# Token attention: the low parts of the Q and K projections move from VectorE to GpSimd, from a second copy by ScalarE

**Trace summary.** One profiled execution on the slowest core, in us unless ns is written; L12 is line 12 of the kernel. 1 busy time (PEld: TensorE's weight loads), 2 busy tenths in 40 slices (PEclk: granted clock), 3 DMA queues, 4 the chain that ended last, 5 costly groups with the idle time before them and its releaser, 6 DMA issues. The chain is left out here.

```text
span 3003.5 us, 48858 instructions
## 1 busy us (share of the span) xinstructions
PE 2730.6 (91%) x15596; PEld 1756.3 (58%) x15596; DVE 1973.4 (66%) x3677; ACT 1421.6 (47%) x2181; POOL 273.5 (9%) x306
## 2 busy tenths in 40 slices
PE   5887878679999999999999999999999986999999
PEld 5777758435455455455555555455555455888887
DVE  4444351457677677677677677677677646788887
ACT  2262351424444445455455455454454444555555
POOL 1001010300000000000000000000000001212122
PEclk9978889769999999999999999999999986999999
DMA  3341330510010000000000000000000000000000
GB/s 121 88 61 37 74 57 5 175 67 3 12 14 3 12 13 3 12 13 3 12 13 3 12 13 3 12 14 3 12 12 1 1 1 1 5 7 3 7 3 8
DMA packets 111395, 69.15 MB, mean 23 GB/s; under 512 B 79896, under 2 KB 105048, under 8 KB 110208
## 3 DMA queue, kind: packets, MB, share of 16 engines
q1 hardware_dynamic: 108608, 55.30, 8.2%
q0 software_dynamic: 2304, 10.77, 2.2%
q10 hardware_dynamic: 288, 0.48, 0.0%
HBM read 45.16 MB, written 22.10 MB: 22 GB/s over the span
## 5 line engine op out<-in xcount | busy, mean ns | idle before, releaser
L1491 ACT ACTIVATE a_p<-a_s,a_bias_s 128x768 f32<-128x768 f32 (+1 forms) x912 | 743.4, 864 | 779.5 <-DVE a_s L1528 707.7
L1559 DVE TENSOR_REDUCE a_tm<-a_m 128x6 f32<-128x768 f32 x864 | 826.7, 957 | 184.6 <-PE a_m L1359 168.1
L1385 PE MATMUL a_o<-a_p,a_v 128*64 128x384 f32 x3456 | 664.9, 501 | 0.0
L1370 PE MATMUL a_s<-a_q_hh,a_k_hl 128*128 128x384 f32 x1728 | 436.6, 362 | 26.8 <-ACT a_p L1491 20.9
L1359 PE MATMUL a_m<-a_k_hl,a_q_hh 64*128 64x384 f32 x1728 | 349.9, 401 | 63.3 <-DVE a_tm L1559 40.8
L1370 PEld LDWEIGHTS a_s<-a_q_hh,a_k_hl 128*128 128x128 f32 x1728 | 285.9, 189 | 125.3 <-ACT a_p L1491 101.6
L1359 PEld LDWEIGHTS a_m<-a_k_hl,a_q_hh 64*128 64x128 f32 x1728 | 164.4, 186 | 331.6 <-DVE a_tm L1559 300.8
L1385 PEld LDWEIGHTS a_o<-a_p,a_v 128*64 128x64 f32 x3456 | 205.7, 136 | 251.2 <-issue 248.2
L1375 PE MATMUL a_s<-a_q_lm,a_k_hl 64*128 64x384 f32 x1728 | 281.6, 395 | 0.0
L1340 POOL TENSOR_TENSOR tok<-tok,a_ho 128x384 f32<-128x384 f32 x96 | 96.3, 1003 | 1759.0 <-DVE a_ho L1596 1759.0
L1528 DVE SCALAR_TENSOR_TENSOR a_s<-a_bias_s,a_s 128x155 f32<-128x155 f32 (+2 forms) x448 | 159.5, 359 | 117.8 <-PE a_s L1375 116.0
(11 more groups left out here) (234 smaller groups left out, 3803.8 us busy)
## 6 DMA issues: line engine op xcount, KB each, us to landing
n_k<-qk_store SPq DMA_DIRECT2D x36, 192.0 KB, 6.1
n_q<-qk_store POOLq DMA_DIRECT2D x36, 192.0 KB, 8.8
v_store<-v_sb SPq DMA_DIRECT2D x6, 1152.0 KB, 5.1
a_v<-v_store SPq DMA_DIRECT2D x16, 432.0 KB, 4.6
e_wf<-w SPq DMA_DIRECT2D x3, 1536.0 KB, 10.1
a_q_lm<-max_store SPq DMA_DIRECT2D x192, 1.5 KB
t<-x SPq DMA_DIRECT2D x2, 1152.0 KB, 7.5
qk_store<-c_k_hi SPq DMA_DIRECT2D x12, 192.0 KB, 1.9
```

The lines of the kernel that those rows point to most:

```text
L1370: pe.matmul(s_ps[:, 2 * (g % 2) + k, 0:BAND], k_hl[a][:, tile(KEY_PAIRS[c][j][k])], q_hh[a][:, chunk(c)], start=True, stop=False)
L1385: mm = pe.matmul(o_ps[k * HALF:(k + 1) * HALF, 0, 0:BAND], vh[a][:, KEY_PAIRS[c][j][k], :], probs[:, 2 * ring(a, g) + k, :], start=(j == 0 ...
L1491: ins = act.activation(probs[:, 2 * ring(a, g) + first:2 * ring(a, g) + last, :], s_ps[:, 2 * (g % 2) + first:2 * (g % 2) + last, 0:BAND], ...
L1559: dve.tensor_reduce(to, m_ps[:, :, 0:BAND].rearrange("p b (t x) -> p b t x", x=TILE), AX.X, ALU.max).then_inc(s["max_read"], 1)
```

**Starting point.**

- median of 3 runs: 3003.53 us (3000.48 to 3011.07)
- the profiled execution's own time: 3005.31 us
- its span in the profile: 3003.5 us
- PE busy: 2730.6 us (91%)
- DVE busy: 1973.4 us (66%)
- ACT busy: 1421.6 us (47%)
- POOL busy: 273.5 us (9%)

**Reference program.**

```python
    x = x + _L0_conv_ref(_gn(x), ...)
    t = _to_tokens(x)                       # 2 images x 2304 tokens x 128
    t = t + _L1_attn_ref(_ln_t(t), ...)     # the change lies here
    t = t + _L1_ffn_ref(_ln_t(t), ...)

def _L1_attn_ref(hidden_states, wq, wk, wv, wo, rel_bias):   # 8 heads of 48
    q = shape(hidden_states @ wq)
    k = shape(hidden_states @ wk)
    v = shape(hidden_states @ wv)
    scores = jnp.einsum('bhqd,bhkd->bhqk', q, k)
    scores = scores + compute_bias(rel_bias, S, S)
    attn = jax.nn.softmax(scores.astype(jnp.float32), axis=-1).astype(scores.dtype)
    out = jnp.einsum('bhqk,bhkd->bhqd', attn, v)
    return out.transpose(0, 2, 1, 3).reshape(B, S, N_HEADS * D_KV) @ wo
```

**Change tried.** ScalarE makes, behind the high part, a plain copy of the PSUM bank into a new SBUF buffer `proj_f` (one buffer of 128x384), and the bank is free after that copy (`proj_kept`). GpSimd subtracts the high part from this copy and writes the low part; for K it does so in two operations of 64 partitions, of which the second waits for the first. ScalarE waits with its next copy until GpSimd has read the last one. VectorE no longer takes part in a projection.

```diff
@@ attention_stage
+        proj_f = sb("a_pf", [P, BAND], F32, ctx)
...
+            def split_proj(m, b, i):                       # GpSimd
+                which, c = PROJ[i]
+                pool.wait_ge(s["proj_kept"], 2 * BANDS * m + i + 1)
+                if which:
+                    tiles = lambda buf: buf.rearrange("p (t x) -> p t x", x=TILE)
+                    for part in range(2):
+                        low = rows(1 - part)
+                        mine = slice((CT * c + part) % 2, CT, 2)
+                        to = tiles(k_hl[b][low, chunk(c)])[:, mine, :]
+                        ins = pool.tensor_tensor(to, tiles(proj_f[low, :])[:, mine, :], to.bitcast(F32), ALU.subtract)
+                        if not part:
+                            ins.then_inc(s["half_lo"], 1)
+                            pool.wait_ge(s["half_lo"], BANDS * m + c + 1)
+                else:
+                    ins = pool.tensor_tensor(q_lm[b][:, chunk(c)], proj_f[:, :], q_hh[b][:, chunk(c)].bitcast(F32),
+                                            ALU.subtract)
+                ins.then_inc(s["proj_lo"], 1)
...
             def step(n, m, m_next, a):                     # GpSimd
-                for c in range(BANDS):
-                    if has_before(n, c):
+                b = 1 - a
+                for i in sets(n):
+                    c, j = divmod(i, SPC)
+                    if j == OUT and has_before(n, c):
...
+                        pool.wait_ge(s["proj_lo"], proj_done(n, m, i))
...
+                    if m is not None and i in PROJ_SET:
+                        p = PROJ_SET.index(i)
+                        if n is not None:
+                            pool.wait_ge(s["added"], BANDS * n + c + (j >= OUT))
+                        if p or left_over(m):
+                            pool.wait_ge(s["proj_lo"], 2 * BANDS * m + p)
+                        split_proj(m, b, p)
...
@@ TensorE: what must be done before the bank is written again
-                    free.append((s["proj_lo"], 2 * BANDS * n + 2 * BANDS))
+                    free.append((s["proj_kept"], 2 * BANDS * n + 2 * BANDS))
...
-                        take((s["proj_lo"], 2 * BANDS * m + p + 1))
+                        take((s["proj_kept"], 2 * BANDS * m + p + 1))
...
@@ ScalarE: project, behind the high part
+                if i or not isinstance(m, int) or m:
+                    act.wait_ge(s["proj_lo"], 2 * BANDS * m + i)
+                act.activation(proj_f[:, :], misc_cols(), ACT.Copy).then_inc(s["proj_kept"], 1)
...
@@ VectorE
-            def split_proj(m, b, i):
-                which, c = PROJ[i]
-                dve.wait_ge(s["proj_hi"], 2 * BANDS * m + i + 1)
-                if which:
...
-                        ins = dve.tensor_tensor(to, tiles(misc[low, 0, 0:BAND])[:, mine, :], to.bitcast(F32), ALU.subtract)
-                else:
-                    ins = dve.tensor_tensor(q_lm[b][:, chunk(c)], misc_cols(), q_hh[b][:, chunk(c)].bitcast(F32),
-                                            ALU.subtract)
-                ins.then_inc(s["proj_lo"], 1)
...
-                    if m is not None and i in PROJ_SET:
-                        split_proj(m, b, PROJ_SET.index(i))
```

More of the change, by code:

```diff
@@ L1162, in attention_stage @@
         s_ps, o_ps, m_ps, misc = psum("a_s", 4), psum("a_o", 1), psum("a_m", 2), psum("a_x", 1)
-        names = ("qk_in", "qk_hi", "qk_lo", "proj", "proj_hi", "proj_lo", "max", "max_near", "max_read", "sided",
+        names = ("qk_in", "qk_hi", "qk_lo", "proj", "proj_hi", "proj_kept", "half_lo", "proj_lo", "max", "max_near", "max_read", "sided",
                  "max_col", "turned", "row_in", "scores", "near", "exp", "weighted", "kept", "z", "recip", "out", "added", "ready")
@@ L1331, in _, with proj_done @@
             pool.sem_inc(s["added"], 1)
+            def split_proj(m, b, i):
[15 more added lines that the diff above has]
+                ins.then_inc(s["proj_lo"], 1)
+            def proj_done(n, m, i):
+                if m is None:
+                    return 2 * BANDS * N
+                return 2 * BANDS * m + sum(k < i for k in PROJ_SET)
             def step(n, m, m_next, a):
-                for c in range(BANDS):
-                    if has_before(n, c):
+                b = 1 - a
+                for i in sets(n):
+                    c, j = divmod(i, SPC)
+                    if j == OUT and has_before(n, c):
                         pn, pc = chunk_before(n, c)
```

**After the run.** New time over old: 0.9932, so faster.

The changed kernel takes 2984.16 us (median of 5 runs, 2977.57 to 2988.21) against 3003.53 us (median of 5, 3000.48 to 3011.07): ratio 0.9932, 95% interval 0.9911 to 0.9952 (the ratios in this text are taken over all runs and are not the quotient of the two medians). The profiled execution took 2988.21 us, its span is 2986.4 us.

The account below looks back on a forecast made before the run. TensorE was taken to bound the attention stage, so work off VectorE pays only where TensorE waits for it. 3003.5 - 14 (reduction waits) - 5 (start) + 1 (copies) = 2985.5 us, range 2969 to 3006 us.

Parts of the forecast that it names:

- the steady part: Half heads with projections: TensorE's 0.9 us wait for the reduction, queued behind VectorE's splits, nearly all goes; 16 heads, 14 us.
- the start: Start of the attention stage, maxima and projections alone: the split sits directly in the chain; 12 x 0.4 us = 5 us saved.
- 1 us of cost: ScalarE's added copies fall into the 1.0 to 1.1 us it idled between a projection and the next exponential; 1 us booked.
- The other side of the prediction: Copies ahead of exponentials delay each of 192 next scores by 0.1 us net: about 3022 us; slower by over 0.3%: 0.12.
- the bank's release: PSUM bank of a projection: freed by ScalarE's copy instead of VectorE's subtraction, no later; no gain booked.
- GpSimd as able to hold its share: GpSimd, nearly idle, takes over the splits; a 128x384 operation at 1003 ns; no cost booked.

**Why the prediction was right.**

**The outcome and its cause.** The kernel went from 3003.53 to 2984.16 us, 19.4 us less, with an interval of 14.4 to 26.7 us; 2985.5 us had been predicted. The main cause is VectorE's in-order queue: the split of each projection (the subtraction that makes its low part) waited there for ScalarE's high part and stood ahead of the near term (the near bias added to the scores) and the reduction of the maxima, which TensorE waits for. With the splits left out altogether for 14 of the 16 heads, with no copy and no split on GpSimd, the kernel took 2987.59 us, 16.9 us less than before, and the four sets of a head's 30 (a set is the work on one or two pairs of key tiles) that had got shorter had the lengths of the changed kernel within 0.014 us. With operations of the splits' shapes back in VectorE's queue, on constants, and all else as in the changed kernel, it took 3026.24 us. With the splits themselves back there, taken from ScalarE's copy, it took 3056.27 us. In both the bank was freed by ScalarE's copy, as in the changed kernel. Both are slower than the kernel before, for reasons of their own that stand below, so they show that the gain needs the queue free and do not measure its size.

The terms were off by more than the sum: 14 us predicted for the steady part and 16.5 us measured, 5 and 3.6 us for the start, 1 us of cost and none. That the errors nearly cancel is luck; that most of the waiting lay where the prediction put it, ahead of the maxima matmuls, is not.

**Where it acts.** The prediction said that TensorE bounds the stage, and that 121.6 us of work taken off VectorE pays only where TensorE waits for it. That held: in the projecting half of a head VectorE's busy time fell from 42.75 to 36.70 us and the half from 57.25 to 55.97 us; the half without projections stayed (55.12 and 55.11 us). Of 15 sets four got shorter.

**The steady term: right in mechanism, too small, and one way was not seen.** Predicted: 0.9 us of waiting for the reduction in each of 16 heads, 14 us. Measured: 16.5 us from the first scores to the last set's, or, added up by set, 1.21 us in each of the 15 halves that project beside another head's scores, about 18 us. The wait for the reduction was the larger part: TensorE's idle time released by it fell from 27.0 to 15.3 us behind the start of the stage. Beside it ran a second way: split, near term, exponential, next set's scores. With the three projections of sets 16, 19 and 21 moved alone the kernel took 2990.00 us, with the other nine alone 2993.37 us. Set 21 became 0.37 us shorter in the one, where its wait for the reduction was gone, and 0.25 us in the other, where that wait was as long as before (0.46 us): this part is the second way's.

**The start of the stage: the wrong wait in part.** Predicted: 12 splits of 0.4 us, 5 us, for the split in the chain, and nothing for the bank. Measured: 3.6 us (48.56 to 45.00 us). TensorE's idle time for the reductions fell only from 13.7 to 12.0 us, and its idle time for the PSUM bank by 1.9 us, from 5.86 to 3.93 us. So about half of what the start gave is the earlier release of the bank.

**ScalarE's copies.** Predicted: 1 us, since they fall into its idle time. Measured: nothing. With 192 copies added to the kernel before, 100.1 us of them, it took 3005.89 us against 3004.65 us, ratio 0.9999 (0.9987 to 1.0011). The other side of the prediction, copies that push the exponentials to about 3022 us, did not come about: in none of the sets with a projection does the first exponential start more than 0.03 us later behind the first score matmul than before, in the median, and in set 19 it starts 0.64 us earlier.

**The bank and GpSimd.** The prediction took the bank's release as no later and GpSimd as able to hold its share. Both held; the bank came earlier, which gave the 1.9 us at the start and nothing behind it, where TensorE never waited for the bank. GpSimd took 1002 ns for a Q part of 384 elements a partition, 725 ns for a K part of 256 and 452 ns for one of 128. The Trainium skill, "GPSIMD Engine Reference", section "Elementwise — side-by-side cycle accounting", gives about 2.6 cycles an element for an operation with two inputs; at the 1.2 GHz of its section "Specifications" an estimate of 277 ns for 128 elements comes of it. The trace agrees: 273 and 277 ns lie between the three sizes. The Q part took nearly twice the 556 ns of VectorE, and no set was longer for it.

**GpSimd beside VectorE.** In the changed kernel VectorE was not slowed: its near term took 363 ns in the mean against 359 ns (and 363 ns too with the splits left out and nothing of them on GpSimd), the reduction 958 against 957 ns. Both work on scores in PSUM. When operations on constants, with two SBUF inputs, were put into VectorE's queue beside GpSimd's splits, two K parts took 1.27 us in one set where they had taken 0.72 us, and the kernel took 3026.24 us. Where they did not overlap a split of GpSimd, or where GpSimd had no split at all, the parts of 128 elements a partition took 286 to 289 ns in the mean; where they overlapped one, 627 ns in the mean. With the Q parts it was GpSimd that got longer, from 1002 to 1073 ns. The Trainium skill, "SBUF — State Buffer", section "Who interferes with whom", states that a VectorE instruction with two SBUF inputs contends with a GpSimd instruction that reads SBUF, and that one with at most one SBUF input, outside the modes that use two ports, does not; the runs agree on both sides.

**Why the splits from the copy cost 52 us.** With VectorE subtracting from ScalarE's copy at its old place, each split started 0.26 to 0.68 us later than before, and ten sets a head were longer. TensorE's idle time released by the reduction rose from 27.0 to 58.4 us behind the start of the stage. The operations themselves were no longer than before (420 and 286 ns for the K parts, 558 ns for Q).

**What to carry to other kernels.**

An in-order queue makes an operation cost more than its duration where it waits for another engine and stands ahead of what the bounding engine needs: ask of each such operation what stands behind it, and take it out first where the bounding engine is seen to wait. How much of an engine's busy time is removed says little: 98 us off VectorE gave 19 us, a quarter of the moves gave more than half of it, and starting the same work 0.26 to 0.68 us later, behind a second copy, cost 52 us. Ask of a buffer that is freed earlier whether the bounding engine waits for it at all: here it did so only at the start of the stage, for 1.9 us of the gain. Before an engine's share is moved, look whether the helper's operation and the ones left behind both read two operands from SBUF.

**What the runs showed that was not expected.**

Two things. First, how sharp the balance is: sets 18, 23 and 24 lost nothing to the splits at their old time, and 0.17 to 0.29 us each when the splits came behind a second copy (kernel 3056.27 us). Second, operations on constants of the old shapes, at the old place of VectorE's queue, left the kernel 22 us slower than the real work had. Their two inputs were in SBUF while GpSimd read SBUF, and 38 of them took over 570 ns where the real ones took at most 428 ns for K and 558 ns for Q. Some also started 0.12 us later than the real ones had. How the 22 us divide between the two is open.
